# An opening with four row buffers and an unsplit mixing product, and ScalarE's one-hots ahead of its waits

### What is the reference?

```python
xn = _layernorm(x)                                   # 1250 x 512
# linear attention of layer 0 (_L0_mix_ref)
q = softmax(xn @ Wq.T, axis=-1) * dim ** (-0.5)
k = softmax(xn @ Wk.T, axis=-2)
context = k.T @ (xn @ Wv.T)
x = q @ context + xn
mix = x @ W1.T @ W2.T + x                            # = x @ (W1.T @ W2.T + I)
# graph convolution of layer 0 (_L0_gnn_ref), here and once more on h
agg = segment_sum(xn[src], dst, N)                   # src, dst: 21,250 edges
agg = agg / maximum(cnt, 1.0)[:, None]
h = relu(agg @ Wl1.T + bl1 + xn @ Wr1.T)
```

### What does the change do?

The row tiles of the opening get four buffers instead of two, and the normalized row goes straight into the place of `xn`'s low part, where ScalarE rounds it; the low parts are subtracted later, beside the first key product. W1, Wv and the turned W2 are no longer split: MI and G are products of the unsplit arrays, and the identity is added by TensorE. ScalarE copies MI whole (`MIf`) and rounds it. The small vectors are loaded and turned last. In the edge stage ScalarE's first two sets of one-hots go ahead of its zeroing of `AT`, its waits for stores and its branch, and VectorE takes the low parts of y one set later.

```diff
-        xt_ = [at(f"x_t{r}", [125, D], F32, T0 + 2048 * r) for r in range(2)]
-        xnf = [at(f"xnf{r}", [125, D], F32, T0 + 4096 + 2048 * r) for r in range(2)]
+        x4_ = [at(f"x_t{r}", [125, D], F32, T0 + 2048 * r) for r in range(WIDE)]
+        xt_ = x4_[0:2]
+        MIf = at("MIf", [128, FB, D], F32, A0)
...
-        WORK = [("wt", w, ib) for w in ("k", "2") for ib in range(FB)] + [("vec",)]
+        WORK = [("wt", w, ib) for w in ("k", "2") for ib in range(FB)]
         WORK += [("mi", b) for b in range(FB)] + [("g", b) for b in range(FB)]
-        WORK += [("wt", "q", ib) for ib in range(FB)]
+        WORK += [("wt", "q", ib) for ib in range(FB)] + [("vec",)]
...
@@ SyncE
+            load_first(0)
+            load_first(1)
             sp.dma_start(rawk[:], natural(L0_mix_Wk)).then_inc(rawk_in, 16)
+            load_first(2)
+            load_first(3)
+            sp.dma_start(raw2[:], natural(L0_mix_W2)).then_inc(raw2_in, 16)
+            sp.dma_start(W1p.lo32[:], natural(L0_mix_W1)).then_inc(unit_in[0], 16)
...
+            for i in range(WIDE, NT):
+
+                sp.wait_ge(ln_xnf, i - WIDE + 1)
+                load_first(i)
+                if i == WIDE + 1:
                     sp.dma_start(Wvp.lo32[:], natural(L0_mix_Wv)).then_inc(unit_in[1], 16)
+                elif i == WIDE + 3:
                     sp.dma_start(rawq[:], natural(L0_mix_Wq)).then_inc(rawq_in, 16)
+            load_vectors()
...
@@ GpSimd
-            split("W1")
-            split("Wv")
...
@@ ScalarE
+                    if w == "2":
+                        completed(act, key)
+                        drain(act.activation(W2T.lo32[:, ib, :], bank(key), ACT.Copy), key)
...
-                    act.wait_ge(mi_sum, b + 1)
-                    act.activation(MI.hi[:, b, :], MI.lo32[:, b, :], ACT.Copy).then_inc(mi_hi, 1)
+                    completed(act, key)
+                    act.activation(MIf[:, b, :], bank(key), ACT.Copy).then_inc(mi_whole, 1)
+                    hi(key, MI.hi[:, b, :], bank(key))
...
             completed(act, ("mo", NT - 1))
-            act.activation(AT[:, 0:4, :], ...).then_inc(at_zero, 1)
-            act.wait_ge(wt_out[0], 16 * 3)
-            act.wait_ge(wt_out[1], 16 * 3)
-            carried(act, ("mo", NT - 1))
-            for i in (NT - 2, NT - 1):
-                x_stored(act, ("xmix", i))
             act.wait_ge(edge_ready, 1)
             fit = act.value_load(flags[0:1, 20:21], min_val=0, max_val=1)
...
             set_still(0)
             set_still(1)
+            act.activation(AT[:, 0:4, :], ...).then_inc(at_zero, 1)
+            act.wait_ge(wt_out[0], 16 * 3)
+            act.wait_ge(wt_out[1], 16 * 3)
+            carried(act, ("mo", NT - 1))
+            for i in (NT - 2, NT - 1):
+                x_stored(act, ("xmix", i))
+
+            with act.If(fit == 0):
...
@@ VectorE
-                    dve.tensor_tensor(MI.lo32[:, b, sl], MI.lo32[:, b, sl], ident[:], ALU.add).then_inc(mi_sum, 1)
...
+                    lo(key, MI.lo[:, b, :], bank(key), MI.hi32[:, b, :])
...
-                    dve.tensor_tensor(xn.lo[:, i, :], xnf[i % 2][:], xn.hi32[:, i, :], ALU.subtract)\
-                        .then_inc(ln_lo, 1)
...
+            def rows_low(tiles):
+                for i in tiles:
+                    dve.tensor_tensor(xn.lo[:, i, :], xn.lo32[:, i, :], xn.hi32[:, i, :], ALU.subtract).then_inc(ln_lo, 1)
+
+            k_maxs(0, rows_low)
...
-                    for key in BESIDE[:2] if g == 0 else beside_after(g - 1) if g <= SETS else []:
+                    for key in BESIDE[:2] if g == 1 else beside_after(g - 2) if g >= 2 else []:
...
@@ TensorE
-                    product(key, opened(key), [(of(W1p, al, jb, blk(key[1])), of(W2T, al, jb, al)) for jb in range(FB)])
+                    o = opened(key)
+                    for jb in range(FB):
+                        ins = pe.matmul(o, W1p.lo32[:, jb, blk(key[1])], W2T.lo32[:, jb, :], start=(jb == 0),
+                                        stop=(jb == FB - 1), skip_group_check=True)
+                        if jb == 0:
+                            pe.matmul(o[:, blk(key[1])], ident[:], ident[:], start=False, stop=False,
+                                      skip_group_check=True)
+                    done(ins, key)
...
-                    product(key, opened(key), [(of(Wvp, al, eb, blk(key[1])), of(MI, al, eb, al)) for eb in range(FB)])
+                        ins = pe.matmul(o, Wvp.lo32[:, eb, blk(key[1])], MIf[:, eb, :], start=(eb == 0),
+                                        stop=(eb == FB - 1))
```

More of the change, by code:

```diff
@@ L321, in build @@
         ln_lo = sem("ln_lo")
-        mi_sum, mi_hi, mi_ready = sem("mi_sum"), sem("mi_hi"), sem("mi_ready")
+        mi_whole = sem("mi_whole")
         k_max = sem("k_max")
@@ L465, in build @@
         UNITS += [("aWv", 1), ("aWq", 0), ("aWk", 1)]
-        WIDE_STAGES = ["xn", "xm0", "xa3", "xm1"]
+        WIDE_STAGES = ["x", "xn", "xm0", "xa3", "xm1"]
         X_LOADS = ["x", "xmix", "xr2", "xq", "xa3", "xm1"]
@@ L658, in build @@
             landed[region] += 16
-            unit_no[name] = (region, landed[region], sum(u != "Wqk1" for u in unit_no) + 1)
+            unit_no[name] = (region, landed[region], sum(u not in ("W1", "Wv", "Wqk1") for u in unit_no) + 1)
         def unit_pair(name):
@@ L681, in load_x, with load_first @@
                 sp.dma_start(xt_[r][:], view[i]).then_inc(x_in[r], 16)
-            load_x(("x", 0), xin, 0)
-            load_x(("x", 1), xin, 1)
+            def load_first(i):
+                r, n = x_no[("x", i)]
+                sp.dma_start(x4_[r][:], xin[i]).then_inc(x_in[r], 16)
+            load_first(0)
+            load_first(1)
             sp.dma_start(rawk[:], natural(L0_mix_Wk)).then_inc(rawk_in, 16)
+            load_first(2)
+            load_first(3)
+            sp.dma_start(raw2[:], natural(L0_mix_W2)).then_inc(raw2_in, 16)
+            sp.dma_start(W1p.lo32[:], natural(L0_mix_W1)).then_inc(unit_in[0], 16)
             def load_vectors():
@@ L698, in load_vectors @@
                                      v.rearrange("(a n) -> a n", a=1)).then_inc(vecs_in, 16)
[L701 to L708, removed]
+            for i in range(WIDE, NT):
+                sp.wait_ge(ln_xnf, i - WIDE + 1)
+                load_first(i)
+                if i == WIDE + 1:
                     sp.dma_start(Wvp.lo32[:], natural(L0_mix_Wv)).then_inc(unit_in[1], 16)
-                elif i == 4:
-                    load_vectors()
-                elif i == 5:
+                elif i == WIDE + 3:
                     sp.dma_start(rawq[:], natural(L0_mix_Wq)).then_inc(rawq_in, 16)
+            load_vectors()
             def load_raw(n):
@@ L754, in _ @@
             completed(sp, ("xt", 0, NT - 1))
-            sp.wait_ge(ln_lo, NT)
+            sp.wait_ge(ln_xnf, NT)
             sp.dma_start(bl2B[:], row(L0_gnn_bl2)).then_inc(row_in, 16)
@@ L1191, in work_hi @@
                     _, w, ib = key
-                    hi(key, {"k": WA, "2": W2T, "q": WB}[w].hi[:, ib, :], bank(key))
+                    if w == "2":
+                        completed(act, key)
+                        drain(act.activation(W2T.lo32[:, ib, :], bank(key), ACT.Copy), key)
+                    else:
+                        hi(key, {"k": WA, "q": WB}[w].hi[:, ib, :], bank(key))
                 elif key[0] == "mi":
                     b = key[1]
-                    act.wait_ge(mi_sum, b + 1)
-                    act.activation(MI.hi[:, b, :], MI.lo32[:, b, :], ACT.Copy).then_inc(mi_hi, 1)
+                    completed(act, key)
+                    act.activation(MIf[:, b, :], bank(key), ACT.Copy).then_inc(mi_whole, 1)
+                    hi(key, MI.hi[:, b, :], bank(key))
                 elif key[0] == "g":
@@ L1206, in _ @@
                     act.wait_ge(ln_xnf, i + 1)
-                    act.activation(xn.hi[:, i, :], xnf[i % 2][:], ACT.Copy).then_inc(ln_hi, 1)
+                    act.activation(xn.hi[:, i, :], xn.lo32[:, i, :], ACT.Copy).then_inc(ln_hi, 1)
                 if i >= 1:
@@ L1276, in _ @@
             completed(act, ("mo", NT - 1))
-            act.activation(AT[:, 0:4, :], zero[0:TILE, 0:1].broadcast_to((TILE, 4 * N))
-                           .rearrange("p (j n) -> p j n", j=4), ACT.Copy).then_inc(at_zero, 1)
-            act.wait_ge(wt_out[0], 16 * 3)
-            act.wait_ge(wt_out[1], 16 * 3)
-            carried(act, ("mo", NT - 1))
-            for i in (NT - 2, NT - 1):
-                x_stored(act, ("xmix", i))
             act.wait_ge(edge_ready, 1)
             fit = act.value_load(flags[0:1, 20:21], min_val=0, max_val=1)
[L1287 to L1300, removed]
             def set_still(g):
@@ L1332, in _ @@
             set_still(1)
+            act.activation(AT[:, 0:4, :], zero[0:TILE, 0:1].broadcast_to((TILE, 4 * N))
+                           .rearrange("p (j n) -> p j n", j=4), ACT.Copy).then_inc(at_zero, 1)
```

(59 more changed lines are left out.)

### What did one profiled run look like?

The page is one execution under the profiler, slowest core; times in us unless marked ns, Lnnn a source line. Parts: engine busy times, 40 slices in busy tenths (PEclk is TensorE's granted clock), DMA queues, the critical chain, the costliest instruction groups (busy, mean ns, idle before and its releaser), DMA issues.

```text
span 1673.7 us, 19704 instructions
## 1 busy us (share of the span) xinstructions
PE 1495.9 (89%) x7225; PEld 1195.6 (71%) x7225; DVE 887.3 (53%) x1635; ACT 536.6 (32%) x1097; POOL 313.4 (19%) x213
## 2 busy tenths in 40 slices
PE   2789997899999597798999998898799999999997
PEld 2677775678778475578888876676577677788885
DVE  5632445786524422867441356589666733256654
ACT  2322224571101022643213412447344462411110
POOL 4000002001100021524021240030411024034223
PEclk9999999999999699899999999998899999899998
DMA  5000364001003633210210112100000003011101
GB/s 162 28 18 0 102 207 160 1 26 63 27 6 137 231 121 119 88 63 21 73 44 26 37 64 73 32 26 1 1 1 20 7 1 112 1 38 50 38 25 62
DMA packets 53232, 96.80 MB, mean 58 GB/s; under 512 B 5461, under 2 KB 13705, under 8 KB 52880
## 3 DMA queue, kind: packets, MB, share of 16 engines
q1 hardware_dynamic: 49536, 88.47, 16.3%
q0 software_dynamic: 3600, 7.03, 1.6%
HBM read 69.37 MB, written 26.11 MB: 57 GB/s over the span
## 4 chain that ended last, share of the span: by engine, by line
PE 69%; DVE 16%; DMA 6%; issue 4%; ACT 4%; POOL 0%; SPq 0%; DVEq 0%; ACTq 0%; POOLq 0%
PE PS L2467 14%; PE PS L2468 14%; PE PS L2469 14%; PE PS L3087 5%; PE PS L2728 3%; PE PS L2729 3%; PE PS L2887 2%; PE PS L2665 2%; PE PS L2904 2%; DVE chmax L2356 2%; PE PS L2742 2%; PE PS L2743 2%; DMA x_mix<-xq 1%; PE PS L3066 1%; DMA x_t<-in_x_dram 1%
## 5 line engine op out<-in xcount | busy, mean ns | idle before, releaser
L3087 PE MATMUL PS<-P,VX 125*128 125x250 f32 (+3 forms) x352 | 125.2, 438 | 0.0
L2356 DVE TENSOR_REDUCE chmax<-PS 125x1 f32<-125x500 f32 (+2 forms) x144 | 76.0, 547 | 56.9 <-PE PS L3020 28.8
L1609 ACT ACTIVATE P<-PS 125x250 f32<-125x250 f32 (+3 forms) x176 | 73.7, 431 | 95.1 <-PE PS L3076 55.3
L3020 PE MATMUL PS<-KA,QA 128*125 128x500 f32 (+2 forms) x144 | 74.6, 549 | 10.2 <-DVE chmax L2356 4.8
L2742 PE MATMUL PS<-y_hi,AT 125*125 125x512 f32 x200 | 81.5, 407 | 2.4 <-DVE y_lo L2284 2.4
L1388 ACT ACTIVATE hE_was<-PS,cols 128x500 f32<-128x500 f32 (+1 forms) x48 | 29.3, 610 | 160.0 <-PE PS L2469 160.0
L2743 PE MATMUL PS<-y_lo,AT 125*125 125x512 f32 x200 | 80.6, 403 | 0.0
L3066 PE MATMUL PS<-QA,KA 128*125 128x250 f32 (+1 forms) x176 | 77.5, 440 | 2.0 <-ACT P L1609 2.0
L946 POOL TENSOR_TENSOR WA_hi<-WA_was,zero 128x2048 fp32r<-128x2048 f32 x6 | 21.7, 3624 | 303.9 <-PE PS L2665 106.8
L2030 DVE SCALAR_TENSOR_TENSOR acc<-PS,gate,acc 125x512 f32<-125x512 f32 x70 | 52.6, 751 | 41.9 <-PE PS L2469 41.8
L1181 ACT ACTIVATE LNS<-LNS 125x1 f32<-125x1 f32 x50 | 10.2, 203 | 189.7 <-DVE LNS L1649 189.6
(11 more groups left out here) (513 smaller groups left out, 4317.2 us busy)
## 6 DMA issues: line engine op xcount, KB each, us to landing
mW_was<-in_L_ffn_W_dram SPq DMA_DIRECT2D x16, 512.0 KB, 3.9
x_t<-in_x_dram SPq DMA_DIRECT2D x20, 250.0 KB
y_slots<-ysl SPq DMA_DIRECT2D x17, 256.0 KB, 2.0
W2all<-in_L_ffn_W_dram SPq DMA_DIRECT2D x8, 512.0 KB
W1all<-in_L_ffn_W_dram SPq DMA_DIRECT2D x8, 512.0 KB
x_mixed<-x_t SPq DMA_DIRECT2D x10, 250.0 KB
x_rows<-xnS SPq DMA_DIRECT2D x10, 250.0 KB
x_two<-X SPq DMA_DIRECT2D x10, 250.0 KB
```

Of the source, the lines that this page charges most:

```text
L1609: drain(act.activation(P[g % NP][:, off:w], bank(key)[0:TILE, off:w], ACT.Exp), key)
L2356: ins = dve.tensor_reduce(chmax[:, a, i, q:q + 1], bank(key)[0:TILE, 0:piece_width(i, q)], AX_X, ALU.max)
L3020: ins = pe.matmul(o[:, 0:even_w], QA[:, h, blk(i, TILE)], KA[:, h, 500 * q:500 * q + even_w], start=True, stop=not diagonal)
L3087: ins = pe.matmul(o[:, off:w], VX[:, b, j, DH * a:DH * a + 2 * DH], P[g % NP][:, off:w], start=(j == 0), stop=(j == last_key(c)))
```

### How fast was the old version?

| what | before |
|---|---|
| time, median of 3 runs | 1679.03 us (1677.6 to 1679.29) |
| profiled execution | 1675.44 us, span 1673.7 us |
| PE busy | 1495.9 us, 89% of the span |
| DVE, ACT, POOL busy | 887.3 us, 536.6 us, 313.4 us |
| PE busy from 30 to 45 us | 4.18 us |
| PE busy from 60 to 75 us | 7.27 us, granted clock 0.77 |
| PE busy from 300 to 380 us | 74.63 us |

### What did the forecast say?

Up to the key stage the kernel was taken as bound by arrival and normalization of row tiles, then by TensorE with one wait. Opening 20, minus 1 given back, plus edge stage 4 made 23 us: 1656 us, between 1647 and 1664.

### Faster or slower?

Faster: a run takes 0.99% less time than it did.

| what | before | after |
|---|---|---|
| median, measured side by side, 7 runs each | 1679.29 us | 1665.05 us (1660.32 to 1672.04) |
| ratio, with its 95% interval | | 0.9901 [0.9879, 0.9924] |
| profiled execution, span | 1675.44 us, 1673.7 us | 1665.05 us, 1663.3 us |

The kernel is faster by 1%, clear of the noise. The ratio makes it 16.6 us (0.0099 x 1679), the two medians 14.2 us. The two profiled executions are 10.4 us apart: the one of before is shorter than its median, so the traces are used for stages, not for the whole.

The account below looks back on a forecast made before the run.

Parts of the forecast that it names:

- The failed step on the edge stage: Start of the edge stage: TensorE's waits of 1.23 us and 3.13 us for one-hots both go, 4.4 us gained.
- The term for the opening: Up to the key stage: first mixing product at about 28 us, key stage at 66 us instead of 86.05, 20 us earlier.
- The tail: End of the opening, before the key stage: 2.5 us of the 38 us from the first mixing product on.
- its 4 us for turns: Opening, from the first mixing product to the key stage: the identity's additions and the turns take about 4 us.
- The term for what the key stage gives back: Key stage: the ten low parts, now beside it, may give back 1 us.
- The way to slower: Opening: TensorE at half clock, unsplit matmuls 55 us instead of 27.5, key stage at 94 us, kernel 1683 us; slower 0.03.

### Why was the prediction right in its direction and wrong in where the time went?

- **The whole.** Forecast were 1656 us, 23 below, in a range from 1647 to 1664. Measured was a ratio of 0.9901 [0.9879, 0.9924], 16.6 us less and 1662.4 us by that, at the upper end of the range; the median of the runs, 1665.05 us, lies 1 us above it. Faster was right; the gain was put too high, and mostly into the wrong stage. That the total came so near is partly luck: two errors of opposite sign, an opening put at 19 us net and measured alone at 3.4, and an edge stage put at 4 us and measured alone at 11.9.
- **The main cause of the gain is in the edge stage.** With the edge stage of the change alone the kernel took 1668.04 us, ratio 0.9929, 11.9 us less; with the opening alone it took 1676.48 us, ratio 0.998 [0.996, 1.0001], 3.4 us, which is not clear of noise. Within the edge stage it is VectorE's order: with only its low parts of y put back in their old place the whole change fell back to a ratio of 0.9968, 11.2 us worse, and the stretch from the first to the last edge set went from 85.98 to 95.18 us (95.38 before the change). With ScalarE's earlier one-hots the first set starts 5.66 us after the first y tile instead of 8.41, the other 2.75 us: 1.23 of them are the wait that went, 1.5 are TensorE's clock in the y tiles ahead of it, and how ScalarE's order could have changed that is not shown.
- **The failed step on the edge stage.** The forecast took 4.4 us for it: one wait of 1.23 us for ScalarE's one-hots and one of 3.13 us for VectorE's. The mechanism was right (VectorE makes the moving one-hots only behind low parts that wait for ScalarE's high parts), but it was counted for the first sets only. TensorE's waits on those one-hots came seven times and summed to 9.3 us in the kernel before; 2.2 us were left after. A term that the sum didn't have came with them: 2.3 us of TensorE's busy time between the first and the last set, at a granted clock of 0.98 before and 1.00 after.
- **The term for the opening.** The forecast had the first mixing product at 28 us and the first key product at 66 us, 20 us gained; measured were 32.50 and 72.14 us, 13.9 gained. The product started 4.5 us late for two reasons. The tiles were normalized at 10.18, 16.30, 21.00, 26.07 and 29.59 us, 4.85 us a tile and not 4; the longest step, the first, holds a wait of 4.37 us for the third tile's load, which was issued behind the first weights. And from the fifth tile, which the first product follows, 2.9 us passed, most of them in ScalarE's rounding and copies (0.63, 0.48 and 0.98 us), where the forecast had about 1. The unsplit matmuls were sized right (0.86 us each), and the wait of 7.73 us between the two products went to 0.30 as forecast. The tail was not: the last row tile and the last turned weights pass through ScalarE and VectorE with no product beside them, 7.3 us from the end of the last product (64.85 us) to the first key product; the sum had 2.5 for the tail and some of its 4 us for turns. From the first mixing product to the first key product that makes 39.6 us where the forecast had 38. Of the 13.9 us the four row buffers bring 9.2: with two in flight the first key product started at 81.33 us (one execution).
- **The term for what the key stage gives back.** Forecast 1 us for the low parts now beside it; measured 5.8 us up to the first turning of q. Some 0.87 of them remain with the waits filled, beside the late low parts. The other 5.0 are TensorE's clock: it waits 3.52 us before the first key product and 3.72 us before k is turned, and after both its 500-column matmuls at first start every 0.42 us instead of 0.23, a granted clock of 0.70 over 20 us against 1.00 before the change. With unused products in the two waits the clock stayed at 1.00 and the 5.0 us came back. The Trainium skill, "TensorE: Matmul & The Clock Gate", section "Wait — 56ns, not 53.3ns?", gives starts spaced by the columns over 1.2 GHz when the array is cold and over 2.4 GHz, with 2.5 ns more, when it is warm; for 500 columns an estimate from that is 0.417 and 0.211 us, against the trace's 0.42 and 0.23: the first agrees, the second is 9% longer.
- **What was not forecast at all.** All four kernels with the new opening and nothing added to TensorE's instruction stream stop for 2.2 to 3.4 us at the same matmul of layer 1's attention queries; that stage took 10.9 to 15.2 us instead of 8.45. With 12 unused products ahead of the first tile, which make the stream as long as before, the stop was gone (8.44 us), but the time, ratio 0.9897 [0.9858, 0.9935], did not move measurably. In each of the four stops a 16 KB packet of the instruction queue landed 1.3 to 1.5 us before TensorE went on, so TensorE most likely waited for its own instructions.
- **What stays open.** At the first turning of q the new opening with four buffers and nothing added has gained 7.5 to 9.2 us in the traces, and the runs with the opening alone are faster by 3.4 us only, between none and 6.7 (the trace of that kernel is of its fastest run, 1669.80 us). The stop may explain a part: it costs 2.4 us of that kernel's layer 1. The rest is spread over later stages that carry the same code and vary from one execution to the next (the query stage from 104.9 to 109.4 us), and no run here pins it down.
- **The way to slower,** a half clock through the whole opening, did not come: of the mixing product the first block was slow (2.04 us for its first unsplit matmul), and from the second block on one took 0.86 us.

### What carries over to other kernels?

When a wait in a steady loop is read at its first turn, count it in the whole loop before sizing it: summed over the loop it was 9.3 us where one row of the timeline showed 3.13, and the slow matmuls behind it cost 2.3 more. On an engine that feeds the bottleneck, put work that waits for a third engine one turn later than the work that the bottleneck waits for; here that order alone was 9.2 us of a loop of 34 sets. A stage moved forward so that it meets a new wait ahead of its matmuls can lose the clock that it had, so look at the spacing of its first matmuls as well as at its start.

### What did the hardware show that was not expected?

- After waits of 3.52 and 3.72 us the matmuls were at half clock, after 2.54 and 2.88 us in the kernel before at full clock; filling the waits kept it full. The length of the wait alone does not tell: q is turned after a wait of 3.09 us in the kernel after, at half clock, and after one of 3.10 us in the kernel before, at full clock. And y starts at half clock after 2.49 us in the kernel before, at full clock after 2.74 in the kernel after.
- A change of 24 matmul records in the first 70 us put a stop of up to 3.43 us into a stage 1000 us later, always between the fifth and the sixth matmul of one tile, in four kernels out of four. It was gone in both kernels that put unused matmuls ahead of it, 12 or 28. A 16 KB packet of the instruction queue landed 1.3 to 1.5 us before each restart; one also landed 1.5 to 1.7 us before the end of a stop of 3.4 to 5.4 us between 537 and 567 us that all eight kernels have.
